# One block for preparation and attention, scales in three rounds, wider stack transfers, ternary weights by ScalarE, and another chunk order at the end

## The edit

`prepare` is gone; its work stands at the head of the attention block. Maxima are reduced over partitions in three rounds: filter, lambda, x, q1 and k1; then q2 and k2; then v and o. PE projects the eight pairs of the first batch with q1 and k1 ahead of q2 and k2, and transfers to `stack` follow each pair. `stack` shares memory with the staged x, and the rows of the q and k weights are permuted on the host so that heads lie inside partitions; a step has 12 stack transfers of four times the bytes instead of 48. The first context chunks are issued before the stack transfers. In the last block the three weight pieces of a chunk come in one contiguous transfer of 768 KB with three buffers, and ScalarE alone makes them ternary: it rounds w divided by the mean by adding 1.5 * 2^23, then takes the sign. The two halves of a Toeplitz matrix lie next to each other in DRAM. Five chunks of the last tile but one move into the next period, and the last tile's second root and output are computed by VectorE while GpSimd computes the first.

```diff
-CX, CQ1, CK1, CQ2, CK2, CV, CO, CK, CLAM = range(9)
+ROUND_AT = 1.5 * 2.0 ** 23
+CK, CLAM, CX, CQ1, CK1, CQ2, CK2, CV, CO = range(9)
 NMAX = 9
...
-COPIES = PER_BLK * 3
+    ((True, True, False), (True, True, True), (False, True, True)))
+COPIES = 3
+def stack_count(n):
+    return 16 * COPIES * (n + 2)
+STACK_HALVES = (slice(0, 3, 2), slice(0, 4, 3), slice(1, 3))
+FILT_PAIR = 5
+PHASES = (slice(CK, CK1 + 1), slice(CQ2, CK2 + 1), slice(CV, CO + 1))
...
-        stack = sb("stack", [3 * HD, 2, NBLK, PER_BLK, 2, S], F16)
+        x_stage = sb("stack", [P, B * KC * S], F32)
+        stack = x_stage[0:3 * HD, :].bitcast(F16).rearrange("p (b j a w s) -> p b j a w s", b=NBLK, j=PER_BLK, a=2, w=2)
         v = sb("v", [P, 2, SB, D], F32)
...
+        staged = lambda i: t["y1T"][:, 2 * i:2 * i + 2, :].rearrange("p q n -> p (q n)") if i < EARLY else t["late_stage"](i)
+        filt = x_rows[0:FILTERS].rearrange("p s n -> p (s n)")[:, 0:D + P]
+        filt_halves = mixed[0:FILTERS].rearrange("p a s n -> p (a s n)").bitcast(F16)[:, 0:2 * (D + P)].rearrange("p (a n) -> p a n", a=2)
+        lam = sb("lam", [P, H], F32)
...
-                        if now["attend"]:
-                            wait_alone(sp, scores_done, b * H + 4 * blk + 4, passed)
-                        wait_alone(sp, stacked, (n * NBLK + blk) * COPIES * 16, passed)
-                        for j in range(PER_BLK):
-
-                            for row, halves in enumerate((slice(0, 3, 2), slice(0, 4, 3), slice(1, 3))):
-                                sp.dma_start(stack[HD * row:HD * row + HD, :, blk, j, :, :],
-                                             qk[HD * j:HD * j + HD, blk % 2, halves, :, :]).then_inc(stacked, 16)
+                        wait_alone(sp, scores_done, b * H + 4 * blk + 4, passed)
+                        for row, halves in enumerate(STACK_HALVES):
+                            sp.dma_start(stack[HD * row:HD * row + HD, blk, :, :, :, :], qk[:, blk % 2, halves, :, :]).then_inc(stacked[blk], 16)
...
-                dst = d["toeplitz"][at:at + TOEP_FILTERS, half]
+                dst = d["toeplitz"][at:at + TOEP_FILTERS, :, half]
...
+            sp.dma_start(filt, d["filt"]).then_inc(filt_loaded, 16)
+            sp.dma_start(lam[:], d["lam"].rearrange("(o h) -> o h", o=1).broadcast_to([P, H])).then_inc(lam_loaded, 16)
+            for k in range(X_PIECES):
+                sp.dma_start(x_stage[:, x_piece(k)], d["xT"][:, x_piece(k)]).then_inc(x_loaded[k], 16)
+            for i in range(6):
+                sp.dma_start(staged(i), d["wproj"][:, i, :]).then_inc(w_loaded[i], 16)
+            sp.dma_start(xT[:, 1, :], d["xT"][:, KC * S:2 * KC * S]).then_inc(xT_loaded, 16)
+            sp.dma_start(w_chunk[:], d["wffn"][:, :, 0:CHUNK]).then_inc(chunk_loaded, 16)
+            for c in range(3):
+                load_ctx(c)
+            for p in range(PAIRS):
+                w, blk = p // NBLK, p % NBLK
+                sp.wait_ge(qk_lo, p + 1)
+                for row, halves in enumerate(STACK_HALVES):
+                    sp.dma_start(stack[HD * row:HD * row + HD, blk, :, :, w, :], qk[:, blk % 2, halves, w, :]).then_inc(stacked[blk], 16)
+                if p == FILT_PAIR:
+                    sp.wait_ge(filt_lo_ready, 1)
+                    sp.dma_start(d["filt_halves"].rearrange("a f n -> f a n"), filt_halves).then_inc(filt_stored, 16)
+            sp.wait_ge(filt_stored, 16)
+            toeplitz(0)
             steps(sp, step, drain)
...
+            pe.wait_ge(x_lo_ready, 2)
+            for p in range(PAIRS):
+                w_at, blk = p // NBLK * 2, p % NBLK
+                wait(pe, qk_lo, p - 3)
+                for i in range(2):
+                    pe.wait_ge(t["w_lo_ready"], w_at + i + 1)
+                    for c in range(KC):
+                        for k, (w, x) in enumerate(((w_hi, x_hi), (w_hi, x_lo), (w_lo, x_hi))):
+                            ins = pe.matmul(ps_s[:, p % 4, i, :], w4(w, w_at + i)[:, c, blk * P:blk * P + P], x[:, 0, c * S:c * S + S],
+                                            start=(c == 0 and k == 0), stop=(c == KC - 1 and k == 2))
+                ins.then_inc(qk_done, 1)
+            pe.wait_ge(t["w_lo_ready"], 6)
+            v_product(0, 0)
+            pe.wait_ge(qk_lo, PAIRS)
+            pe.wait_ge(ident_ready, 1)
             steps(pe, step, drain)
...
+            def pair_hi(p):
+                w, blk = p // NBLK, p % NBLK
+                act.wait_ge(qk_done, p + 1)
+                if blk >= 2:
+                    act.wait_ge(stacked[blk - 2], 16 * COPIES * (w + 1))
+                act.copy(qk[:, blk % 2, 0:4:2, w, :], ps_s[:, p % 4]).then_inc(qk_hi, 1)
+            act.wait_ge(scaled, 1)
+            x_scale = load_scale("x_scale", t["scale"][0:1, CX:CX + 1])
+            for k in range(2):
+                act.activation(x_hi[:, 0, x_part(k)], x_stage[:, x_part(k)], ACT.Copy, scale=x_scale).then_inc(x_hi_ready, 1)
+            weight_hi(act, t, staged(0), 0)
+            weight_hi(act, t, staged(1), 1)
+            act.activation(filt_halves[:, 0, :], filt, ACT.Copy, scale=t["scale"][0:FILTERS, CK:CK + 1]).then_inc(filt_hi_ready, 1)
+            pair_hi(0)
+            act.wait_ge(scaled, 2)
+            weight_hi(act, t, staged(2), 2)
+            weight_hi(act, t, staged(3), 3)
+            pair_hi(1)
+            pair_hi(2)
+            act.wait_ge(scaled, 3)
+            weight_hi(act, t, staged(4), 4)
+            pair_hi(3)
+            pair_hi(4)
+            weight_hi(act, t, staged(5), 5)
+            pair_hi(5)
+            split_x(1, 1, 0)
+            split_x(1, 1, 1)
+            pair_hi(6)
+            pair_hi(7)
+            act.wait_ge(v_done, 1)
+            act.copy(v[:, 0, 0, :], ps_g[:]).then_inc(v_ready, 1)
+            act.wait_ge(unscaled, 1)
+            score_scale = [load_scale(f"score_scale{w}", t["score_scale"][0:1, w:w + 1]) for w in range(2)]
             steps(act, step, drain)
...
+            for k, at in enumerate(PHASES):
+                pool.wait_ge(max_ready, k + 1)
+                pool.partition_all_reduce(maxima[:, at], part_max[:, at], P, RMAX).then_inc(all_max, 1)
             steps(pool, step, drain)
...
+            ch = Chain(dve, prep_chain)
+            def weight_max(i):
+                dve.wait_ge(w_loaded[i], 16)
+                ch.then(dve.tensor_reduce(part_max[:, CQ1 + i:CQ1 + i + 1], staged(i), AX, ALU.max, apply_absolute_value=True))
+            def scale_of(k):
+                at = PHASES[k]
+                dve.wait_ge(all_max, k + 1)
+                ch.then(dve.tensor_scalar(maxima[:, at], maxima[:, at], 1e-30, None, ALU.max))
+                ch.then(dve.tensor_scalar(pow2[:, at].bitcast(I32), maxima[:, at].bitcast(I32), EXP_MASK, None, ALU.bitwise_and))
+                ch.then(dve.reciprocal(t["scale"][:, at], pow2[:, at]))
+                if k == 0:
+                    ch.then(dve.tensor_scalar(t["scale"][:, CK:CK + 1], t["scale"][:, CK:CK + 1], 8192.0, None, ALU.mult))
+                    ch.then(dve.tensor_scalar(t["scale"][:, CLAM:CLAM + 1], t["scale"][:, CLAM:CLAM + 1], 0.5, None, ALU.mult))
+                    at = slice(CX, CK1 + 1)
+                ch.then(dve.tensor_scalar(t["scale"][:, at], t["scale"][:, at], 4.0, None, ALU.mult))
+                dve.nop().then_inc(scaled, 1)
+            def pair_lo(p):
+                w, blk = p // NBLK, p % NBLK
+                dve.wait_ge(qk_hi, p + 1)
+                dve.tensor_tensor(qk[:, blk % 2, 1:4:2, w, :], ps_s[:, p % 4], qk[:, blk % 2, 0:4:2, w, :], ALU.subtract).then_inc(qk_lo, 1)
+            ch.then(dve.memset(part_max[:], 0.0))
+            dve.wait_ge(filt_loaded, 16)
+            ch.then(dve.tensor_reduce(part_max[0:FILTERS, CK:CK + 1], filt, AX, ALU.max, apply_absolute_value=True))
+            dve.wait_ge(lam_loaded, 16)
+            ch.then(dve.tensor_reduce(part_max[:, CLAM:CLAM + 1], lam[:], AX, ALU.max, apply_absolute_value=True))
+            ch.then(dve.tensor_scalar(part_max[:, CLAM:CLAM + 1], part_max[:, CLAM:CLAM + 1], 1.0, None, ALU.add))
+            for k in range(X_PIECES):
+                dve.wait_ge(x_loaded[k], 16)
+                ch.then(dve.tensor_reduce(x_max[:, k:k + 1], x_stage[:, x_piece(k)], AX, ALU.max, apply_absolute_value=True))
+            ch.then(dve.tensor_reduce(part_max[:, CX:CX + 1], x_max[:], AX, ALU.max))
+            weight_max(0)
+            weight_max(1)
+            dve.nop().then_inc(max_ready, 1)
+            weight_max(2)
+            scale_of(0)
+            weight_max(3)
+            dve.nop().then_inc(max_ready, 1)
+            for k in range(2):
+                dve.wait_ge(x_hi_ready, k + 1)
+                dve.scalar_tensor_tensor(out=x_lo[:, 0, x_part(k)], in0=x_stage[:, x_part(k)], scalar=t["scale"][:, CX:CX + 1],
+                                         in1=x_hi[:, 0, x_part(k)], op0=ALU.mult, op1=ALU.subtract).then_inc(x_lo_ready, 1)
+            weight_lo(dve, t, staged(0), 0)
```

(147 more changed lines are left out.)

108 lines of the change are left out of this document (63 added, 45 removed).

## The program it belongs to

```python
# attention: 16 heads of 32
attn1 = softmax(q1 @ k1.T / sqrt(32)); attn2 = softmax(q2 @ k2.T / sqrt(32))
out = ((attn1 - lam * attn2) @ v) @ o_w.T
x = layernorm(x + out)
# convolution: v = x, x1 = x2 = context, viewed as 32 groups of 8 rows
kv = vr[:, :, :, None, :] * x2r[:, :, None, :, :]
y = causal_convolution(kv, k) + kv * skip          # one filter of 512 taps for each group
x = layernorm(x + einsum('bhijl,bhil->bhjl', y, x1r))
# feed forward, 512 -> 1365 -> 512
def ternary_quant(w):
    s = mean(abs(w)); return clip(round(w / s), -1, 1) * s
x = layernorm(x + (silu(x @ w1q.T) * (x @ w3q.T)) @ w2q.T)
```

## The kernel as it stood

| what | value |
|---|---|
| time, median of three runs | 1119.28 us (1118.06 to 1120.47) |
| profiled execution | 1119.32 us, span 1117.5 us |
| PE / PEld busy | 951.5 us (85%) / 657.5 us (59%) |
| DVE / ACT / POOL busy | 822.0 us (74%) / 594.6 us (53%) / 447.5 us (40%) |
| mean granted TensorE clock | 0.959 |
| DMA | 138.38 MB, mean 124 GB/s |
| chain by engine | PE 41%, DVE 3%, DMA 2%, issue 1% |
| stack transfers | 384 of 64.0 KB, 2.1 us to landing |

### Profiler output for the unedited kernel

The page is one execution under the profiler, slowest core; times in us unless marked ns, Lnnn a source line. Parts: engine busy times, 40 slices in busy tenths (PEclk is TensorE's granted clock), DMA queues, the critical chain, the costliest instruction groups (busy, mean ns, idle before and its releaser), DMA issues. The chain is left out here.

```text
span 1117.5 us, 20747 instructions
## 1 busy us (share of the span) xinstructions
PE 951.5 (85%) x7237; PEld 657.5 (59%) x7237; DVE 822.0 (74%) x1470; ACT 594.6 (53%) x1677; POOL 447.5 (40%) x808
## 2 busy tenths in 40 slices
PE   0284889898989898976747799999999999999985
PEld 0263666767777676753424466666666666666653
DVE  7654998888888889897678977757566665657443
ACT  0333888888887878796635565232223332332221
POOL 0000223232322223232337754756657484756321
PEclk9987999999999999998679899999999999999988
DMA  9247543444343544346028864555355443554000
GB/s 365 74 110 219 149 116 102 141 105 144 98 132 92 139 111 127 112 130 163 21 65 238 212 182 111 123 142 123 104 123 128 123 124 92 122 122 119 10 20 20
DMA packets 83064, 138.38 MB, mean 124 GB/s; under 512 B 9776, under 2 KB 58992, under 8 KB 77584
## 3 DMA queue, kind: packets, MB, share of 16 engines
q1 hardware_dynamic: 82960, 137.06, 44.9%
HBM read 103.38 MB, written 16.86 MB: 108 GB/s over the span
## 5 line engine op out<-in xcount | busy, mean ns | idle before, releaser
L649 ACT ACTIVATE probs<-ps_s,neg_bias 128x256 f32<-128x256 f32 x512 | 236.1, 474 | 86.1 <-DVE neg_bias L821 85.5
L1112 PE MATMUL ps_c<-w_qkv,prod_hi 128*128 128x512 f16 (+3 forms) x1024 | 218.6, 303 | 22.2 <-DVE gated L1320 15.7
L1255 POOL TENSOR_TENSOR prod_lo<-prod,prod_hi 128x1024 f16<-128x1024 f32 x64 | 143.3, 2246 | 148.6 <-ACT prod_hi L1195 119.1
L813 DVE TENSOR_REDUCE row_max<-ps_s 128x4 f32<-128x1024 f32 x128 | 156.2, 1220 | 48.6 <-PE ps_s L463 47.9
L474 PE MATMUL ps_p<-x_halves,w_qkv 128*128 128x256 f16 x1344 | 160.1, 277 | 21.4 <-DVE qk L827 21.4
L1155 PE MATMUL ps_h<-y_hi,w_qkv 128*128 128x256 f16 x704 | 161.3, 276 | 1.4 <-DVE y_lo L1352 1.4
L1155 PE MATMUL ps_h<-y_lo,w_qkv 128*128 128x256 f16 x704 | 161.2, 275 | 0.0
L474 PEld LDWEIGHTS ps_p<-x_halves,w_qkv 128*128 128x128 f16 x1344 | 132.6, 99 | 41.7 <-DVE qk L827 24.2
L1112 PEld LDWEIGHTS ps_c<-w_qkv,prod_hi 128*128 128x128 f16 x1024 | 99.8, 99 | 87.5 <-issue 23.5
L1112 PE MATMUL ps_c<-w_qkv,prod_lo 128*128 128x512 f16 (+3 forms) x512 | 149.1, 304 | 0.0
L1363 DVE SCALAR_TENSOR_TENSOR g<-h,ffn_scal,ps_h 128x256 f32<-128x256 f32 x88 | 42.0, 477 | 132.0 <-ACT h L1222 132.0
(11 more groups left out here) (192 smaller groups left out, 1721.9 us busy)
## 6 DMA issues: line engine op xcount, KB each, us to landing
stack<-qk SPq DMA_DIRECT2D x384, 64.0 KB, 2.1
x_halves<-in_ctx_gate SPq DMA_DIRECT2D x16, 1024.0 KB, 9.3
xT<-in_ctx_gate SPq DMA_DIRECT2D x16, 1024.0 KB, 7.0
w_chunk<-in_wffn SPq DMA_DIRECT2D x8, 1056.0 KB, 6.2
w_chunk<-in_wffn SPq DMA_DIRECT2D x33, 256.0 KB, 5.2
toeplitz<-filt_halves_dram SPq DMA_DIRECT2D x8, 1024.0 KB
w_qkv<-toeplitz SPq DMA_DIRECT2D x32, 256.0 KB, 3.5
x_stage<-in_xT SPq DMA_DIRECT2D x4, 1024.0 KB, 9.0
```

The costliest lines, as they stand in the source:

```text
L649: ins = act.activation(probs[:, slot % 4, w, s, :], ps_s[:, 2 * (slot % 2) + w, s, :], ACT.Exp, bias=neg_bias[:, slot % 2, w, s:s + 1], sc ...
L813: dve.tensor_reduce(row_max[:, hp], ps_s[:, 2 * hp:2 * hp + 2], AX, ALU.max).then_inc(max_done, 1)
L1112: ins = pe.matmul(ps_c[:, n % 2, mb * P:D], x[:, h % 2, cols].rearrange("p g i j -> p (g i j)"), toep[:, h % TOEP_SLOTS, half, 0:D - mb * ...
L1255: pool.tensor_tensor(prod_lo[:, h % 2, at], prod[:, h % 2, at], prod_hi[:, h % 2, at], ALU.subtract).then_inc(lo_ready, 1)
```

## Expected

Three places were taken to decide: PE's waits at the start, ScalarE's weight-piece wait and DVE's load in the middle, and the end's normalization. 14 + 12 + 8 + 4 + 3 = 41 us, so 1078 us, range 1064 to 1096.

## Timing with the edit

Run time went down by 3.6%.

The changed kernel takes 1077.3 us (median of four runs, 1075.24 to 1083.07) beside 1118.67 us for the kernel before: a ratio of 0.9636, 95% interval 0.9595 to 0.9677, 41.4 us less. The profiled execution took 1078.76 us, span 1077.0 us.

The account below looks back on a forecast made before the run.

Parts of the forecast that it names:

- First scores 14 us earlier by taking q1 and k1 first: Start: only q1 and k1 ahead of the first product, PE starting at 33 to 35 us, scores near 66 instead of 80.00.
- 12 us from the context loads: Start, after first scores: context loaded early removes PE's 13.31 us wait behind a context maximum in DVE's queue; 12 us taken.
- 8 us in the middle: Ternary weights: nine pieces ahead instead of four (ScalarE waits 9.38 us) and 23 us of work off DVE return about 8.
- 4 us from five chunks moved into idle time: End: five chunks fill PE's idle time while the last tile is normalized; 4 us.
- 3 us from the second root on VectorE: End: tail from last residual to last output falls from 8.9 to 6.1 us with the second root on DVE; 3 us.
- Nothing from fewer transfers in steady attention, nothing where TensorE is full: Steady attention: no PE wait put down to the stack, so no gain; 700 to 1000 us: PE busy throughout, nothing moves.
- The strongest way to slower: Four blocks, seven steps: wider stack transfers land 2.1 us later ahead of each, 59 us, making 1137 us; chance of slower 0.03.

## Review

### Why the prediction was right, and where its reasons fell short

The kernel went from 1118.67 to 1077.3 us. The main cause is the start. Before, TensorE had its first product at 47.96 us and its first scores at 80.00, then stood for 13.31 us; after, the two are at 33.68 and 67.58 us, and the first two row maxima (VectorE's, over the scores of a head) lie 4.65 us apart instead of 19.00. Up to the second batch, whose first row maximum is the 17th, this gives 22.9 us of the 40.5 by which the two profiled executions differ (12.7 + 14.4 - 4.2). The middle gives 7.1 us, the end 7.2, and 3.1 lie in the last step of attention.

Point by point, with the five terms that the prediction added up to 41 us:

- **First scores 14 us earlier by taking q1 and k1 first.** Measured 12.7 us, and the first product at 33.68 us lay in the 33 to 35 foretold. But the reason given, less work for VectorE ahead of the first products, was only part of it. With all six maxima taken first and everything else as changed, the first row maximum came 7.4 us later; with stack transfers of 64 KB instead of the wider ones it came 3.2 us later. The prediction counted VectorE's instructions and left the transfers out. In the kernel before, the queue that issues them and ScalarE, which waits for a buffer to be emptied, held the first batch too:

```profile
57.51 17.49 SPq L424 DMA_DIRECT2D stack<-qk  x24
...
76.54 1.07 ACT L663 CAST qk<-ps_s 128x512 f16<-128x512 f32 x2 [6.18 <-DMA stack<-qk]
```

  24 issues of 64 KB took 17.49 us, 0.73 us each. Larger ones hardly take longer: in the changed kernel six of 128 KB took 4.05 us (0.68 each) and three of 256 KB 1.95 (0.65 each), so fewer and larger transfers free this queue. The trace of before had the first of these lines.
- **12 us from the context loads.** The wait ahead of the second row maximum gave 14.4 us, of which 4.2 came back in the next stage, where VectorE waits 3.27 us for a context chunk that is loaded only once a buffer is free; 10.2 us net. (In three kernels with the same code in this stage it took 54.77 to 57.16 us, before 53.19, so 1.6 to 4.2 us come back, depending on the execution.) With the three loads issued behind the stack transfers the second row maximum came 7.8 us later, and the 17th 4.2. So the mechanism is shown for the place of the loads. That the number of issues ahead of them counts too is read from the wait of 9.93 us behind 24 of them, beside 16.45 behind 48; and with 48 issues again, the early loads kept, VectorE waited 6.64 us for a later chunk instead of 3.27.
- **8 us in the middle.** Measured 7.1 us, from the first to the 29th gate (one for each unit of convolution), where the weights are made ternary. The prediction summed a wait of 9.38 us of ScalarE for a weight piece and 23 us of work taken off VectorE as one gain. The first was misread. The 9.38 us in the chain are the transfer from its issue to its landing; ScalarE worked for the first half of it and idled 4.29 us:

```profile
599.81 0.72 ACT L1201 ACTIVATE sign<-w_chunk,limit 128x512 f16<-128x512 f32 x1 [4.29 <-DMA w_chunk<-in_wffn]
```

  Over the whole stretch from 575 to 700 us it waited for pieces five times, 11.8 us in all. The runs tell the two parts apart: with ternary weights on two engines again and the new loads kept, this stage was 8.6 us longer; with 256 KB pieces and ScalarE's arithmetic kept, 5.8 us longer. Each alone, the new loads give nothing (95.80 us beside 94.28 before) and the new arithmetic 1.4 (92.92). Only together do they give 7.1: with the new loads alone TensorE waits 20.5 us for VectorE's gates, with the new arithmetic alone ScalarE waits 18.8 us for pieces. VectorE's relief was also larger than assumed. The groups of the kernel before from 575.8 to 696 us show it:

```profile
L1325 DVE SCALAR_TENSOR_TENSOR w_qkv<-w_chunk,limit,below 128x512 f16<-128x512 f32 x33 | 38.6, 1171 | 2.6 <-ACT below L1204 2.6
```

  38.6 us, not the 23 counted; even at the shortest of the 33, 731 ns, they would be 24.1. VectorE's busy time over these gates fell by less, 31.8 us (from 98.9 to 67.1), in part because its products, which read two operands in SBUF, took 3.3 us longer.
- **4 us from five chunks moved into idle time.** Measured 4.5 us, by putting the old order back.
- **3 us from the second root on VectorE.** From the last tile's first residual to the last output it is 6.4 us instead of 8.9, which is 2.6. No run undid this part alone; with the old chunk order and this part kept, the last stage was still 2.7 us shorter than before (102.15 us beside 104.85).
- **Nothing from fewer transfers in steady attention, nothing where TensorE is full.** The stage from the 17th to the 113th row maximum took 341.10 us before, 340.94 after and 340.93 with narrow transfers; that from the 29th to the 117th gate 339.18 and 339.17. The strongest way to slower, a transfer time lost in each of four blocks of seven steps, did not happen, though the transfers do land later (5.9 us instead of 2.1): no wait of TensorE in the changed kernel is put down to one of them.
- **Not foreseen: 3.1 us in the last step of attention.** TensorE's work there is the same. Its granted clock was 0.74 from 504 to 548 us before, with TensorE busy for 31.3 of 44 us, and 0.80 from 481 to 522 us after, with 27.9 of 41; both are means of stretches at 2.4 and at 1.2 GHz. With the new code there the stage took 81.69 to 84.67 us in the six other kernels, so these 3.1 us can't be put down to the change.

So the time was foretold within 1 us, and part of that is luck. The five terms, foretold as 41 us, measured 12.7 + 10.2 + 7.1 + 4.5 + 2.6 = 37.1; the 3.1 us that can't be put down to the change make up most of the difference. And two terms were near for reasons that were partly wrong: the first for a cause that gives 7.4 of its 12.7 us, the third because a misread wait and a relief counted too small were added up, though the two depend on each other. What stays open: up to the second row maximum, which came 27.1 us earlier, the rounds, the wider transfers and the early context loads put back singly account for 7.9, 2.5 and 7.8 us, 18.2 in all; up to the 17th, which came 22.9 us earlier, for 5.3, 5.4 and 4.2, 14.9 in all. The rest lies in parts that were not undone alone, among them the missing border between two blocks and the order in which TensorE projects the first batch, or in parts that hide each other.

### What to carry to other kernels

Count the queue that issues transfers as an engine: 48 issues at some 0.73 us each delayed a load behind them, and with it VectorE and then TensorE, which stood for 13 us, while in steady attention splitting the transfers four times finer cost nothing. In a chain of waits, don't read the length of a transfer as the time that an engine stood: the 9.38 us transfer kept its reader idle for 4.29. Before summing two gains in one stage, ask what ends the wait once the first is gone; if the second cost ends it, neither alone gives much, and only both together do. Near the end of a kernel, look for work that can be moved into the gaps of the last normalizations.

### What the runs showed of the hardware

Wider stack transfers make the DMA queues busier for the same bytes. Busy time from 200 to 400 us, before, changed, and changed with 64 KB transfers (the last three numbers are granted clock, DMA share and GB/s):

```profile
200.00:400.00 200.00, 183.63 (x1569) 139.79 (x1568) 178.27 (x368) 169.06 (x586) 56.77 (x186) 1.00 0.44 124
```

```profile
200.00:400.00 200.00, 185.53 (x1576) 140.34 (x1575) 178.97 (x371) 167.57 (x583) 57.98 (x196) 1.00 0.64 120
```

```profile
200.00:400.00 200.00, 186.22 (x1583) 140.96 (x1581) 177.73 (x369) 167.18 (x582) 55.18 (x183) 1.00 0.36 122
```

At 120 to 124 GB/s the share is 0.44, 0.64 and 0.36. The reason was not tried; here it cost nothing, since nothing waited for these transfers in that stretch.

An operation of VectorE takes up to three and a half times its length beside GpSimd. The ternary operation of the kernel before had a median of 747 ns and a longest of 2650. 12 of its 33 took 1.15 us or more, and a GpSimd operation ran beside each of them; the other 21 took 0.73 to 0.76 us. One of the long ones, VectorE's and then GpSimd's timeline of the kernel before (GpSimd's row holds two operations, of which the first ends at 631.38 us):

```profile
629.31 2.61 DVE L1325 SCALAR_TENSOR_TENSOR w_qkv<-w_chunk,limit,below 128x512 f16<-128x512 f32 x1
```

```profile
628.15 5.76 POOL L1255 TENSOR_TENSOR prod_lo<-prod,prod_hi 128x1024 f16<-128x1024 f32 x2 [2.24 <-ACT prod_hi L1195]
```

The Trainium skill, SBUF — State Buffer, section "SBUF: two separate sides", says that a VectorE operation with two inputs in SBUF and a GpSimd operation that reads SBUF take their shared ports as an exclusive lock, one after the other. The trace agrees: the ternary operation reads a piece and `below`, both in SBUF, and its 2.61 us lie inside GpSimd's 5.76 and end 0.55 us behind the first of the two operations, while the gate operation, whose one input is in PSUM, stayed between 672 and 692 ns in all 128 cases, 48 of them beside a GpSimd operation of this kind.
